# Ends of two attentions interleaved with the first expert tiles, combinations re-ordered and moved to GpSimd

**Trace summary.** How to read it: one execution, slowest core, us unless ns; L and a number is a source line. 1 busy time by engine, 2 the same in 40 slices (tenths; PEclk the granted TensorE clock), 3 DMA queues, 4 the chain that set the end, 5 groups by cost and what they waited for, 6 DMA issues and landing times. The chain is left out here.

```text
span 909.2 us, 16187 instructions
## 1 busy us (share of the span) xinstructions
PE 706.4 (78%) x4188; PEld 546.0 (60%) x4188; DVE 578.2 (64%) x1551; ACT 586.6 (65%) x2407; POOL 362.2 (40%) x744
## 2 busy tenths in 40 slices
PE   4999999995568855898899999899977479776400
PEld 2767676773467754565677777677655378765400
DVE  3777777784263534578888899888897264333203
ACT  2898888881244535687899999999867145454202
POOL 1224444346463553443223222232237407372273
PEclk9999999996598977899999999999999599997755
DMA  3793000000123443400000000000001124451211
GB/s 95 257 329 110 1 1 1 2 1 16 45 97 105 122 120 115 195 1 2 1 1 1 1 1 1 1 2 1 1 4 44 58 72 141 117 146 52 65 53 31
DMA packets 44228, 54.82 MB, mean 60 GB/s; under 512 B 3877, under 2 KB 39589, under 8 KB 43497
## 3 DMA queue, kind: packets, MB, share of 16 engines
q1 hardware_dynamic: 37912, 39.64, 13.8%
q0 software_dynamic: 5792, 13.41, 4.7%
q10 hardware_dynamic: 432, 0.73, 0.3%
HBM read 37.47 MB, written 27.89 MB: 72 GB/s over the span
## 5 line engine op out<-in xcount | busy, mean ns | idle before, releaser
L645 ACT ACTIVATE probs<-bank,neg_max 128x128 f32<-128x128 f32 x768 | 272.7, 371 | 60.1 <-DVE neg_max L675 56.8
L518 PE MATMUL bank<-kj,qg 128*128 128x512 f32 x384 | 201.2, 606 | 0.0
L675 DVE TENSOR_REDUCE neg_max<-bank 128x4 f32<-128x512 f32 x192 | 132.3, 689 | 68.5 <-PE bank L518 60.2
L645 ACT ACTIVATION_READ_ACCUMULATOR probs<-bank,neg_max 128x1 f32 x768 | 160.2, 209 | 0.0
L681 DVE TENSOR_TENSOR probsT_lo<-bank,probsT_hi 128x512 fp32r<-128x512 f32 x192 | 131.6, 686 | 15.8 <-ACT probsT_hi L615 14.0
L1251 ACT ACTIVATE hidT<-bank,wq_buf 128x128 f32<-128x128 f32 x276 | 85.6, 364 | 83.6 <-PE bank L1204 83.6
L763 POOL TENSOR_TENSOR v_pad<-v_f,zero_row 128x64 fp32r<-128x64 f32 x96 | 30.5, 339 | 248.1 <-DVE v_f L716 248.1
L544 PE MATMUL bank<-probsT_hi,v_pad 128*128 128x256 f32 x384 | 110.3, 368 | 17.1 <-ACT stage L984 12.8
L1204 PE MATMUL bank<-xqT,wq_buf 128*128 128x128 f32 x552 | 98.0, 307 | 32.7 <-DVE wq_buf L1270 25.1
L615 ACT ACTIVATE probsT_hi<-bank 128x512 fp32r<-128x512 f32 x192 | 117.6, 613 | 8.8 <-PE bank L525 8.1
L525 PE MATMUL bank<-front,probs 128*128 128x128 f32 x768 | 118.2, 277 | 3.8 <-ACT probs L645 2.7
(11 more groups left out here) (200 smaller groups left out, 1175.0 us busy)
## 6 DMA issues: line engine op xcount, KB each, us to landing
pack<-in_pack SPq DMA_DIRECT2D x1, 5136.0 KB, 15.5
slot_x<-in_zeros SPq DMA_DIRECT2D x2, 2560.0 KB, 39.2
xq<-slot_x SPq DMA_DIRECT2D x18, 256.0 KB, 3.7
slot_y<-eo SPq DMA_DIRECT2D x18, 256.0 KB, 2.5
pack<-in_pack SPq DMA_DIRECT2D x1, 2568.0 KB, 19.7
slot_x<-in_empty SPq DMA_DIRECT2D x2, 1056.0 KB, 26.9
xq<-slot_x SPq DMA_DIRECT2D x6, 264.0 KB, 3.5
xq<-slot_b SPq DMA_DIRECT2D x6, 256.0 KB, 3.5
```

Source lines behind the costliest of these rows:

```text
L518: nc.tensor.matmul(bank[slot(g, 2)][:], qg[:, par, g, :], kj[:, par].rearrange("p a b -> p (a b)"), start=not layer.causal, stop=True).the ...
L645: ins = nc.scalar.activation(probs[:, g, j, :], bank[slot(g, 2)][:, j * 128:(j + 1) * 128], ACT.Exp, bias=neg_max[:, g, j:j + 1], accum_ou ...
L675: nc.vector.reduce_max(neg_max[:, g, :], sc, AX, negate=True).then_inc(p.max, 1)
```

**Old kernel.**

| | before |
|---|---|
| time, median of 3 (lowest to highest) | 908.58 us (907.25 to 910.03) |
| profiled execution, its own time / its span | 911.05 / 909.2 us |
| mean granted TensorE clock of that execution | 0.895 of full speed |
| TensorE busy | 706.4 us (78%) |
| ScalarE busy | 586.6 us (65%) |
| VectorE busy | 578.2 us (64%) |
| GpSimd busy | 362.2 us (40%) |

**Computes.**

```python
x = _layernorm(x + _L0_attn_ref(...))     # 16 heads of 8, causal
x = _layernorm(x + _L0_xattn_ref(...))    # cosine attention against ctx_768
x = _layernorm(x + _L0_ffn_ref(...))      # 8 experts, 2 in turn, inner layer norm with gamma, beta
x = _layernorm(x + _L1_attn_ref(...))     # 16 heads, sliding window
x = _layernorm(x + _L1_xattn_ref(...))    # attention to ctx_768, no mask
x = _layernorm(x + _L1_ffn_ref(...))      # 16 experts, 3 per token, weights normalised
return x

# the first mixture
for i in range(TOP_K):                    # TOP_K = 2
    eo = _selected_expert(boost, topk_idx[:, :, i], W1, b1, W2, b2)
    outs.append(eo)
    if i < TOP_K - 1:
        boost = boost + ALPHA * eo        # ALPHA = 0.5
fused = sum(topk_vals[:, :, i:i + 1] * outs[i] for i in range(TOP_K))
return _layer_norm(residual + fused, ln_gamma, ln_beta)

# the second mixture
hidden = relu(einsum('btd,edh->bteh', x, W1) + b1)
expert_out = einsum('bteh,ehd->bted', hidden, W2) + b2
return einsum('bte,bted->btd', gate_topk, expert_out)
```

**Modification.** The attentions become generators that yield after every piece. The first attention is stopped after piece (16, 1) and the later one after piece (48, 1); the tiles of the mixture begin there, and each of the first tiles (14 of the first mixture, 8 of the second) is preceded by two pieces of the attention. The first mixture is cut 7 to 9 batches instead of 8 to 8; its first routing stands one step earlier, its second routing stands in one place before the second run. A tile's second products and its bias come two tiles late instead of one, over three buffers of hidden rows and other banks. The combination of the first mixture is done in five groups (4, 3, 3, 3, 3 batches), its products and sums by GpSimd in place of ScalarE and VectorE. The combination of the second mixture stands behind all tiles, on VectorE by pairs of batches and at the end by single ones, with one fetch semaphore and one store per batch. The copy of x ahead of the transposition is dropped, and the addition of epsilon goes from GpSimd to VectorE.

```diff
--- before.py
+++ after.py
+SPLIT_0 = ((0, 7), (7, 16))
+SPLIT_1 = ((0, 8), (8, 16))
+GROUPS_0 = ((0, 0, 4), (0, 4, 7), (1, 7, 10), (1, 10, 13), (1, 13, 16))
...
                         if live(p, i + 1):
-                            layer, _ = place(p, i + 1)
-                            need(pe, p.copied, i + 2)
+                            layer, b = place(p, i + 1)
+                            if layer is p.layers[0] and b == GB:
+                                pe.wait_ge(s_tokens, TOKENS)
+                            if layer is p.layers[1]:
+                                pe.wait_ge(fusing.x, b + 1)
+                            if layer is p.layers[2]:
+                                pe.wait_ge(p.x, i + 2 - B)
                             need(pe, p.v, i + 1)
-                            last = nc.tensor.transpose(bank[6][:, 384:512], xs[:, n, :], ident[:])
-                            last.then_inc(p.turned, 1)
+                            nc.tensor.transpose(bank[6][:, 384:512], batch(b), ident[:]).then_inc(p.turned, 1)
...
         def attention_pool(pool, p, beside):
 
             def step(i, par):
-                if p is first and i == 2:
+                if p is first and i == GB:
                     pool.wait_ge(s_tokens, TOKENS)
-                if live(p, i + 2):
-                    layer, b = place(p, i + 2)
-                    if layer is p.layers[1]:
-                        pool.wait_ge(fusing.x, i + 3 - B)
-                    if layer is p.layers[2]:
-                        pool.wait_ge(p.x, i + 3 - B)
-                    need(pool, p.turned, i + 1)
-                    nc.gpsimd.tensor_copy(xs[:, par, :], x_all[:, bass.ds(b * XS, C)]).then_inc(p.copied, 1)
                 if live(p, i - 2):
                     need(pool, p.y, i - 3)
                     layer, b = place(p, i - 2)
-                    nc.gpsimd.tensor_tensor(xb[:, par, :], x_all[:, bass.ds(b * XS, C)], layer.bo[:],
+                    if layer is p.layers[1]:
+                        pool.wait_ge(fusing.x, b + 1)
+                    if layer is p.layers[2]:
+                        pool.wait_ge(p.x, i - 1 - B)
+                    nc.gpsimd.tensor_tensor(xb[:, par, :], batch(b), layer.bo[:],
                                             ALU.add).then_inc(p.res, 1)
                 (cosine_pool if p is first else logits_pool)(pool, p, i)
+                beside(i, 0)
                 if live(p, i + 1):
                     pool.wait_ge(p.v, i + 2)
                     need(pool, p.pv, 4 * i)
                 if p is first:
                     cosine_rstd_pool(pool, gates0, i)
                 if live(p, i - 2):
-                    pool.wait_ge(p.mv, i - 1)
-                    nc.gpsimd.tensor_tensor(ve[:, par, :], mv[:, par, 1:2], ln_eps[:, 0:1],
-                                            ALU.add).then_inc(p.rstd, 1)
-                    pool.wait_ge(p.rstd, 2 * i - 3)
+                    pool.wait_ge(p.mv, 2 * i - 2)
                     nc.gpsimd.tensor_tensor(rs[:, par, :], ve[:, par, :], minus_half[:, 0:1],
                                             ALU.pow).then_inc(p.rstd, 1)
 
-                beside(i)
+                beside(i, 1)
+                yield i
 
             for i in p.steps(1):
-                step(i, i % 2)
+                yield from step(i, i % 2)
 
 
...
+        LAG = 2
+
+        def up_bank(t):
+            return bank[1 + t % 3]
+
+        def down_bank(t):
+            return bank[(6, 4)[t % 2]]
+
+        def joins(m, tile):
+
+            return tile.j == 0 and m.follows(tile.f)
+
+        def turns_next(m, tile):
+
+            return (tile.j == min(1, m.quads_of[tile.f].n - 1) and tile.f + 1 < m.quads
+                    and not m.follows(tile.f + 1))
+
         def tiles_pe(pe, m, beside):
 
             def turn_quad(f):
                 pe.wait_ge(m.quad[f % 3], 16 * (f // 3 + 1))
-                need(pe, m.quadTs, f - 1)
+                need(pe, m.quadTs, f)
                 for j in range(m.quads_of[f].n):
-                    last = nc.tensor.transpose(bank[f % 2][:, cols(j)], xq[:, f % 3, j, 0:C], ident)
+                    last = nc.tensor.transpose(bank[0][:, cols(j)], xq[:, f % 3, j, 0:C], ident)
                 last.then_inc(m.quadT, 1)
 
...
-            turn_quad(0)
-            late = None
+            late = []
             for tile in m.tiles:
                 t, j = tile.t, tile.j
-                if m.follows(tile.f) and j == 0:
-                    down(t - 1, late)
-                    late = None
+                if joins(m, tile):
+                    while late:
+                        down(*late.pop(0))
+                beside(t)
+                if t == 0 or joins(m, tile):
                     turn_quad(tile.f)
                 if j == 0:
                     pe.wait_ge(tile.run.route.owners, tile.run.route.part + 1)
                     at = owners(mybir.EngineType.PE, tile.run, tile.q, m.n)
                     pe.wait_ge(m.quadTs, tile.f + 1)
                 up(tile)
-                if late is not None:
-                    down(t - 1, late)
-                if j == min(1, m.quads_of[tile.f].n - 1) and tile.f + 1 < m.quads and not m.follows(tile.f + 1):
+                late.append((t, at[j]))
+                if len(late) > LAG:
+                    down(*late.pop(0))
+                if turns_next(m, tile):
                     turn_quad(tile.f + 1)
-                late = at[j]
-                beside(t)
-            down(len(m.tiles) - 1, late)
+            while late:
+                down(*late.pop(0))
 
...
-            weights(m.tiles[0])
-            weights(m.tiles[1])
+            for tile in m.tiles[0:3]:
+                weights(tile)
+            late = []
             for tile in m.tiles:
+                if joins(m, tile):
+                    while late:
+                        keep(late.pop(0))
                 beside(tile.t)
-                if tile.t + 2 < len(m.tiles):
-                    weights(m.tiles[tile.t + 2])
-                keep(tile)
-
-        def back_pool(pool, m, run):
+                if tile.t + 3 < len(m.tiles):
+                    weights(m.tiles[tile.t + 3])
+                late.append(tile)
+                if len(late) > LAG:
+                    keep(late.pop(0))
+            while late:
+                keep(late.pop(0))
+
+        def back_pool(pool, m, run, beside):
             for tile in m.tiles:
                 if tile.run is run:
+                    beside(tile.t)
...
+        def beta0_pool(pool, p, group):
+
+            need(pool, p.full, group.i - 1)
+            nc.gpsimd.tensor_tensor(piece(xbeta, group), tokens(group), every(beta, group), ALU.add).then_inc(p.xbeta, 1)
+
+        def sum0_pool(pool, p, group):
+
+            z, s = piece(zt, group), piece(tt, group)
+            own = fetched0[:, group.lo:group.lo + group.n]
+            pool.wait_ge(group.route.gated, group.route.part + 1)
+            pool.wait_ge(group.fetched, 16 * group.n)
+            if group.i >= 2:
+                pool.wait_ge(p.x, groups[group.i - 1].lo)
+            nc.gpsimd.tensor_tensor(s, own[:, :, C:2 * C], gates(group, 0), ALU.mult)
+            linked(pool, p, nc.gpsimd.tensor_tensor(z, own[:, :, 0:C], gates(group, 1), ALU.mult))
+            linked(pool, p, nc.gpsimd.tensor_tensor(z, z, tokens(group), ALU.add))
+            nc.gpsimd.tensor_tensor(s, s, z, ALU.add).then_inc(p.sum, 1)
+
+        def full0_pool(pool, p, group):
+
+            z, s = piece(zt, group), piece(tt, group)
+            pool.wait_ge(p.inner, group.i + 1)
+            linked(pool, p, nc.gpsimd.tensor_tensor(z, z, every(gamma, group), ALU.mult))
+            pool.wait_ge(p.xbeta, group.i + 1)
+            nc.gpsimd.tensor_tensor(s, z, piece(xbeta, group), ALU.add).then_inc(p.full, 1)
...
+        def sum1_dve(dve, p, r, bs):
+
+            for b in bs:
+                if b < SPLIT_1[0][1]:
+                    dve.wait_ge(mixed[b], 16 * TOP * SPLIT_1[0][1])
+                else:
+                    dve.wait_ge(mixed[b], 16 * TOP)
+            for k in range(TOP):
+                for b in bs:
+                    if k > 0:
+                        dve.wait_ge(p.sum, TOP * bs[0] + (k - 1) * len(bs) + b - bs[0] + 1)
+                    at = b - r.lo
+                    nc.vector.scalar_tensor_tensor(mixes[:, b % 8, :], fetched1[:, b, k, :], r.gate[:, k, at:at + 1],
+                                                   mixes[:, b % 8, :] if k else batch(b), ALU.mult, ALU.add
+                                                   ).then_inc(p.sum, 1)
+            dve.wait_ge(p.sum, TOP * (bs[-1] + 1))
+            for b in bs:
+                nc.vector.bn_stats(fst[:, b, :], mixes[:, b % 8, :])
+            dve.drain()
+            for b in bs:
+                nc.vector.bn_aggr(fmv[:, b, :], fst[:, b, :]).then_inc(p.mv, 1)
+            dve.wait_ge(p.mv, 2 * bs[0] + len(bs))
+            for b in bs:
```

(255 more changed lines are left out.)

462 lines of the change are left out of this document (187 added, 275 removed).

**After the run.** Run time went down by 3.4%.

The changed kernel takes 877.65 us (median of 4 runs, 874.98 to 881.32) against 908.33 us before in the same comparison (907.25 to 910.03): a ratio of 0.966, with a 95% interval of 0.962 to 0.970, so 30.7 us or 3.4% faster. The forecast was 870 us, between 848 and 891. The profiled execution has a span of 878.8 us and a mean granted clock of 0.902 (0.895 before). TensorE is busy for 692.5 us (706.4 before), VectorE for 592.0, ScalarE for 570.8, GpSimd for 359.9: the work has hardly changed, the waiting has.

A forecast was written before the change was run, and what follows sets the result against it. The prediction took the stages to stand in series, with TensorE idle between them. Its terms summed as 20 + 6 + 6 + 11 - 4 = 39 us, so 869.6 us, predicted as 870 us, between 848 and 891.

The forecast's parts named there:

- The gain at that place: Second part of the second mixture, TensorE busy 12.91 us of 20: combinations gone, second products a tile later, 6 us gained.
- The first attention's end: Sends one step earlier let tiles start about 30 us sooner, sharing time with the rest of the attention: 20 us gained.
- shared time: At the first attention's end, tiles share their time with the attention's remaining work, which does not shrink: 20 us gained.
- the way to the other side: Coupling: in-order engines wait for each other's laid-in pieces, tiles keep the attention end's pace; 912 us with GpSimd groups, slower 0.05.
- The second attention's end: 2.66 us of 10 busy; the 24 sends end at about the same time, only light steps behind are hidden: 6 us.
- The end: Behind the last fetches, one batch's work and a quarter-size store take about 10 us instead of 21: 11 us less.
- the row of 24 fetches: At the end, GpSimd issues 24 fetches in one chain from 858.53 to 888.28, which the change leaves.
- The losses: Second routing in one piece before the second run, and more GpSimd work in the later attention: 4 us lost.
- the forecast's 50: Later attention: about 50 us more GpSimd work, where GpSimd has room but holds up its steps.
- The other way to a slower kernel: Long GpSimd groups add 1.3 us to each of 32 attention steps, 42 us, eating the gain: 912 us; slower 0.05.

**Why the prediction was right, and where its terms were wrong.**

**The outcome.** The kernel became 30.7 us faster (908.33 to 877.65 us) chiefly because the combination of the second mixture's first half no longer stands between the tiles of its second half. From the first fetch of the first half to the first fetch of the second, a stretch that the second half's tiles fill, it takes 41.7 us in place of 68.3, 26.5 us of the 30.4 between the two profiled spans. With this combination alone moved behind all tiles in the kernel before, the stretch took 44.7 us and the time fell by 15.9 us; with the first half's sums and statistics put back between the tiles of the changed kernel, the stretch took 67.3 us and the time rose by 23 us. The mechanism is a wait inside programs that run in order. GpSimd issues 24 fetches in a row before the addition that VectorE waits for. VectorE waits 9.6 us for it and copies no weights meanwhile. TensorE has no tile to work on for 12.6 us and goes on at a granted clock of 0.50 for the next 5.3 us. The amount of work is not the cause: the sums put back added 8.8 us of VectorE's busy time and 25.6 us to the stretch, with VectorE waiting 12.2 us for the fetches. The Trainium skill, "Trainium Architecture — The Big Picture", in "Inside one NeuronCore", says that each engine has its own instruction stream and that they meet only through semaphores; this trace agrees.

**The gain at that place was forecast as 6 us.** The forecast named two causes there, combinations gone and second products a tile later, and took the idle share from one window of 20 us (820 to 840, 12.9 us busy at a clock of 0.72). The stop itself lay mostly just ahead of that window: from 812 to 826 us TensorE was busy for 1.4 us of 14. Read from fetch to fetch, the stage had 22 us of TensorE idle in 68 us. This is the term that was wrong the most. Of its two causes the runs bear out one: with second products one tile late in the changed kernel the time was 877.55 us, the same, and from TensorE's first work in the second half to the fetches behind it 52.2 us against 51.2.

**The first attention's end was forecast to give 20 us and gave 6.2 at the last row sent back by the first run of tiles.** The tiles did start 21.5 us sooner (first hidden activation at 224.8 against 246.3 us), but 14 tiles then took 39.6 us to their last row sent back, where 15 tiles had taken 24.3. The forecast allowed for shared time, but reckoned with the work of the attention's end and not with its pace: a tile's pieces stand behind the attention's waits on every engine. This is the coupling that the forecast had as the way to the other side; it did not turn the sign, it ate most of the gain. With both attentions run to their end ahead of their tiles the row came at 268.4 us in place of 264.4, so 4 of the 6.2 us are the laid-in end, and the kernel took 881.4 us, 1.3 to 3.9 us more by the comparison taken: the laid-in ends together are worth little.

**The second attention's end was forecast to give 6 us and gave nothing that can be seen.** Its tiles start hardly sooner, counted from the first send (first hidden activation 45.6 us behind it, 46.3 before). The sends of the first half were spread over 37.3 us in place of 34.1, and the routing of the second half was moved from tiles 1 to 16 to tiles 8 to 21, behind the attention's end. From the first send to the first fetch the changed kernel takes 118.1 us, the one before 110.4: 7.7 us lost. The spread of the sends is 3.2 us of that. The other 4.5 us lie between the last send and the first fetch (80.8 us against 76.3), and with the attention run to its end first that part took 76.9 us, so it is laying the end in that costs most of them. Which wait carries the cost was not settled: packing the second half's routing closer placed its slots 2 us sooner and shortened this part to 77.9 us, but left the time at 877.7 us.

**The end was forecast to give 11 us and gave 1.9.** Behind the last fetch 13.75 us are left in place of 20.92, not 10: the last normalisation ends at 869.6 us, 4.5 us behind the last fetch, and the span at 878.8. These last 9.2 us hold the store of one batch and the program's end. Before, with a store of four batches, they were 7.8 us, so the smaller store gained nothing there. And the row of 24 fetches, taken as unchanged, grew from 28.8 to 34.1 us from first start to last start, as the change puts seven powers of GpSimd between them (0.76 us each). The experiment that left only three powers there took 31.3 us for the same row, 0.83 us each.

**The losses were forecast as 4 us and came to 5.1.** They are 2.4 us between the last row sent back by the first run of tiles and the first fetch of the first mixture, a stretch that holds the second routing in one piece, and 2.7 us in 30 steps of the later attention with all that the change does there, from the fetches in step 15 to the first send of the second mixture (313.7 us against 311.1). In those 30 steps GpSimd's busy time rose by 7.7 us (95.9 to 103.6), not by the forecast's 50. The other way to a slower kernel that the forecast named, 1.3 us in each of 32 steps, did not come. A gain that the forecast did not have stands against the losses: 8.6 us between the first fetches of the first mixture and step 15. A likely reason is that the later attention starts behind the combination of 4 batches there and no longer of 8; no run isolated this.

**The sum.** The forecast gain was 39 us and the measured one 31. The ends of the two attentions and the end of the program, forecast at 37 us together, came to 0.4 us between the marks (6.2 - 7.7 + 1.9). The second half's tiles gave 26.5 us in place of 6, 8.6 us were not foreseen, and 5.1 us were lost in place of 4. That the total lay in the range is luck: these errors cancelled. The direction was right on the right ground, that TensorE waits between and inside the stages and the change takes waits away.

**What to carry to other kernels.**

When a piece is laid between the tiles of a pipeline, ask what stands ahead of the thing it waits for in the *other* engine's program: a short addition behind 24 DMA issues of 1.25 us each is a wait of up to 30 us, and it stops every tile behind it. (No run here tried that addition ahead of the last 12 fetches, which it did not need.) Put such a piece where what it needs is long done, or behind the last tile when the engines are idle there anyway. And take the size of a gain from a whole stage between two marks that both kernels have, not from one window of round numbers.

**What the runs showed of the hardware.**

After a stop TensorE went on at half its clock for a while. In the changed kernel, ahead of the second half of the second mixture (TensorE's timeline; us, us, line, count):

```profile
778.77 1.11 PE L1250 MATMUL bank<-front,xq 128*128 128x128 f32 x4 [8.68 <-DMA xq<-slot_x]
779.67 1.06 PE L1258 MATMUL bank<-xqT,wq_buf 128*128 128x128 f32 x4
...
783.94 0.99 PE L1266 MATMUL bank<-pack,hidT 128*128 x4
784.77 0.60 PE L1250 MATMUL bank<-front,xq 128*128 128x128 f32 x4
785.21 0.61 PE L1258 MATMUL bank<-xqT,wq_buf 128*128 128x128 f32 x4
```

Four records of products take 1.06 us up to 783.9 us and 0.61 us from 784.8; the granted clock is 0.50 from 778.77 to 784.77 and 1.00 from there to 788.25. The seven groups from 778.77 to 784.77 take 6.0 us; from 784.8 on such a group starts every 0.45 us, so by this estimate the stop of 8.7 us cost 2.9 us beyond its own length. The Trainium skill, "TensorE: Matmul & The Clock Gate", in "What's actually happening", gives 1.2 GHz for an engine that has been idle and 2.4 GHz for one that has been busy; this trace agrees.
